# A selective scan with a feed-forward layer on eight cores: the last chunk's block sums over r*r moved among the squares of e, and six weight tiles loaded earlier

## The edit

The four sums over r\*r of the last chunk stand behind the squares of tiles 5, 7, 9 and 11, and the variance that they feed is taken behind tile 14 of e instead of tile 9. TensorE's sums follow three tiles behind its matmuls instead of two. All rest weights get new places: tiles 0 to 4 in unused slots of r, tile 5 in the buffer of e, tiles 6 to 10 in the two weight slots, 11 to 15 in the place of diagB. Tiles 0 to 5 are sent by SyncE in steps 100, 103, ..., 115; 6 to 15 by GpSimd behind the last step.

```diff
-S_WR = 100
+S_WR = (100, 103, 106, 109, 112, 115)
-ST_LAG = 2
+ST_LAG = 3
+SRR_LAST = (5, 7, 9, 11)
...
-def rest_at(kt):
-    return sum(NDT - PART[q] for q in range(4, kt))
+def rest_places():
+    sizes = [("r", 40), ("e", 8), ("w0", 16), ("w1", 16), ("d", 128)]
+    places, i, at = [], 0, 0
+    for kt in range(NKT):
+        n = NDT - PART[kt]
+        while at + n > sizes[i][1]:
+            i, at = i + 1, 0
+        places.append((sizes[i][0], at))
+        at += n
+    return places
+REST = rest_places()
+N_EARLY = sum(where in ("r", "e") for where, at in REST)
...
+    def w_rest_in(s, kt):
+        where, at = REST[kt]
+        flat = {"r": s.r_b[:, 12:22, :].rearrange("p s t -> p (s t)"),
+                "e": s.e_k[:].rearrange("p s t -> p (s t)"),
+                "w0": s.w_sl[:, 0, :, :].rearrange("p d k -> p (d k)"),
+                "w1": s.w_sl[:, 1, :, :].rearrange("p d k -> p (d k)"),
+                "d": s.diagB[:].rearrange("p k b n t -> p (k b n t)")}[where]
+        return flat[:, at * 128:(at + NDT - PART[kt]) * 128].rearrange(
+            "p (d k) -> p d k", k=128)
...
-            if c == LAST and st == S_WR:
-                s.load_w_rest(e, 0)
-                s.load_w_rest(e, 1)
+            for kt in range(N_EARLY):
+                if c == LAST and st == S_WR[kt]:
+                    s.load_w_rest(e, kt)
...
     def load_w_rest(s, e, kt):
         S = s.sem
-        if kt < 2:
+        where = REST[kt][0]
+        if where == "r":
             e.wait_ge(S["ffn_mm"], NCH * NKT)
             e.wait_ge(S["rt_in"], LAST * NDT * 16)
-        elif kt < 4:
-            e.wait_ge(S["part_mm"], NKT - 3 + kt)
+        elif where == "e":
+            e.wait_ge(S["et0"], LAST * NKT // 2 * 16)
+            e.wait_ge(S["et1"], LAST * NKT // 2 * 16)
+        elif where == "d":
+            e.wait_ge(S["b_mm"], NK)
         else:
-            e.wait_ge(S["b_mm"], NK)
+            e.wait_ge(S["part_mm"], NKT - 1 if where == "w0" else NKT)
...
         s.gpsimd_cmul(e, NK - 1)
-        for kt in range(2, NKT):
+        for kt in range(N_EARLY, NKT):
             s.load_w_rest(e, kt)
...
-            if kt == 2:
+            if kt == ST_LAG:
                 e.wait_ge(S["mrow_ev"], NCH)
                 e.matmul(s.ps_st, s.eye_b[:], s.zero_b[:], start=True,
                          stop=False, skip_group_check=True)
...
         for kt in range(NKT):
-            if kt < 2 * NTB and kt % 2 == 0:
-                s.scalar_srr(e, LAST, kt // 2)
             e.wait_ge(S["e_ev_v"], kt + 1)
             if kt >= 4:
                 e.wait_ge(S["st_mm"], kt - 3)
             act(s.prod[:, kt % 4, :], s.e_last(kt), AF.Square
                 ).then_inc(S["sq_l"], 1)
+            if kt in SRR_LAST:
+                s.scalar_srr(e, LAST, SRR_LAST.index(kt))
...
-            if kt == 9:
+            if kt == 14:
                 s.last_variance(e)
```

More of the change, by code:

```diff
@@ L43 @@
     "cmul", "u_h", "u",
-    "part_mm", "part_ev", "wr0", "wr1", "st_mm",
+    "part_mm", "part_ev", "st_mm",
     "et_l", "out_p", "x_l", "s_ev", "e_ev_v", "o_ev_p",
-) + tuple("wl%d" % kt for kt in range(2, 16))
+) + tuple("wr%d" % kt for kt in range(16))
 TP = (1, 3, 5)
@@ L300, in part_x @@
                 11: 10, 14: 12}[kt]
-    def w_rest(s, kt, dt):
[L304 to L323, removed]
+    def w_rest_in(s, kt):
[7 more added lines that the diff above has]
+            "p (d k) -> p d k", k=128)
+    def w_rest(s, kt, dt):
+        return s.w_rest_in(kt)[:, dt - PART[kt], :]
     def e_last(s, kt):
@@ L505, in load_w_rest @@
         S = s.sem
-        if kt < 2:
+        where = REST[kt][0]
+        if where == "r":
             e.wait_ge(S["ffn_mm"], NCH * NKT)
             e.wait_ge(S["rt_in"], LAST * NDT * 16)
-        elif kt < 4:
-            e.wait_ge(S["part_mm"], NKT - 3 + kt)
+        elif where == "e":
[3 more added lines that the diff above has]
+            e.wait_ge(S["b_mm"], NK)
         else:
-            e.wait_ge(S["b_mm"], NK)
+            e.wait_ge(S["part_mm"], NKT - 1 if where == "w0" else NKT)
         e.dma_start(out=s.w_rest_in(kt), in_=s.wbf_d[kt, :, PART[kt]:NDT, :]
-                    ).then_inc(S["wr%d" % kt if kt < 2 else "wl%d" % kt], 16)
+                    ).then_inc(S["wr%d" % kt], 16)
     def gpsimd_program(s, e):
@@ L1019, in ffn_rest @@
                 e.wait_ge(S["e_ev_v"], kt - 5)
-            e.wait_ge(S["wr%d" % kt if kt < 2 else "wl%d" % kt], 16)
+            e.wait_ge(S["wr%d" % kt], 16)
         for dt in range(first, end):
```

## The computation

```python
x_dbl = einsum('bld,kd->blk', x, x_proj_w)        # 128 dt ranks, 16 B, 16 C
delta = softplus(einsum('blr,dr->bld', x_dbl[..., :128], dt_proj_w) + dt_proj_b)
state = exp(delta * A) * state + delta * B * x     # scan over time
r     = x + (sum_n state * C + x * D_param)
z     = layernorm(r)
e     = einsum('bln,nk->blk', z, weight) * scale   # 2048 x 2048
# e is scaled to tanh(|e|) / |e|, then by min(0.99 / |o|, 1)
out   = layernorm(z + e)
```

## The kernel as it stood

| | |
|---|---|
| median of 3 runs | 1290.77 us (1289.91 to 1291.6) |
| the profiled execution | 1286.83 us, span 1285.3 us (core 0) |
| spans of the eight cores | 1274.0 to 1285.3 us |
| VectorE busy | 1190.1 us (93%), of it 862.1 + 281.1 us scans |
| ScalarE / GpSimd / TensorE busy | 989.8 / 958.3 / 940.7 us |
| last scan ends | 1212.1 us |
| normalisation of the last chunk begins | 1267.5 us |

### Profiler output for the unedited kernel

One profiled execution on the slowest core, in us unless ns is written; L12 is line 12 of the kernel. 1 busy time (PEld: TensorE's weight loads), 2 busy tenths in 40 slices (PEclk: granted clock), 3 DMA queues, 4 the chain that ended last, 5 costly groups with the idle time before them and its releaser, 6 DMA issues.

```text
span 1285.3 us, 27617 instructions; the slowest of 8 cores (1274.0 to 1285.3 us)
## 1 busy us (share of the span) xinstructions
PE 940.7 (73%) x8529; PEld 578.0 (45%) x8529; DVE 1190.1 (93%) x615; ACT 989.8 (77%) x1711; POOL 958.3 (75%) x656
## 2 busy tenths in 40 slices
PE   3456666766688996766688997667589998878852
PEld 1344444444445554444454554444355554445421
DVE  1999999999999999999999899999999999999725
ACT  1576766777677899899777698899877798999544
POOL 1976776667986676788996567788997666799932
PEclk9588888888899999888799899888889999998976
DMA  7487788665669974243659875435549965465855
GB/s 109 91 130 142 132 112 152 104 119 97 128 91 201 170 144 83 50 117 79 164 84 169 181 145 91 54 89 120 128 92 165 171 141 104 95 152 147 161 108 157
DMA packets 336430, 159.62 MB, mean 124 GB/s; under 512 B 311216, under 2 KB 319632, under 8 KB 334496
## 3 DMA queue, kind: packets, MB, share of 16 engines
q1 hardware_dynamic: 325680, 133.32, 53.1%
q0 software_dynamic: 10608, 24.55, 11.5%
HBM read 83.29 MB, written 25.23 MB: 84 GB/s over the span
## 4 chain that ended last, share of the span: by engine, by line
DVE 28%; ACT 24%; issue 23%; SPq 8%; POOL 6%; PE 6%; DMA 4%; ACTq 1%; DVEq 0%; POOLq 0%
DVE h L1534 27%; ACT dae_x L1162 11%; ACT dae_x L1160 6%; SPq L485 4%; POOL r_b L722 2%; SPq L440 2%; POOL g L618 2%; PE pa L861 1%; DMA x_b<-xT 1%; PE pb L929 1%; DMA uT<-u_b 1%; ACT delta L1149 1%; SPq L413 1%; DMA w_sl<-wbf 1%; ACT r_b L1199 1%
## 5 line engine op out<-in xcount | busy, mean ns | idle before, releaser
L1534 DVE TENSOR_TENSOR_SCAN h<-dae_x,state,pa 128x1024 bf16<-128x1024 f32 x384 | 862.1, 2321 | 15.1 <-PE pa L861 11.9
L618 POOL TENSOR_TENSOR g<-h,C_rep 128x1024 bf16<-128x1024 bf16 x320 | 678.0, 2126 | 231.7 <-DVE h L1534 223.4
L861 PE MATMUL pa<-diagB,uT 128*128 128x128 bf16 x4096 | 357.0, 232 | 257.8 <-DVE h L1534 236.1
L1160 ACT ACTIVATE dae_x<-delta,c_A 128x512 f32<-128x512 bf16 x512 | 367.2, 717 | 203.0 <-DVE h L1534 202.4
L861 PEld LDWEIGHTS pa<-diagB,uT 128*128 128x128 bf16 x4096 | 272.8, 103 | 446.4 <-issue 433.2
L1162 ACT ACTIVATE dae_x<-delta,c_A 128x511 f32<-128x511 bf16 x512 | 361.8, 707 | 0.0
L1534 DVE TENSOR_TENSOR_SCAN h<-dae_x,pa 128x1024 bf16<-128x1024 f32 x128 | 281.1, 2263 | 4.9 <-PE pa L861 4.4
L929 PE MATMUL pb<-r_b,w_sl 128*128 128x512 bf16 x768 | 199.1, 381 | 8.5 <-DMA w_sl<-wbf 8.5
L821 PE MATMUL pb<-g,eye_b 128*128 128x512 bf16 x320 | 134.3, 420 | 15.1 <-ACT r_b L1199 11.5
L823 PE MATMUL pb<-g,eye_b 128*128 128x512 bf16 x320 | 133.3, 416 | 0.0
L840 PE MATMUL pb<-diagC,hT 128*128 128x128 bf16 x1536 | 132.0, 235 | 0.8 <-DMA hT<-h 0.8
(11 more groups left out here) (176 smaller groups left out, 783.3 us busy)
## 6 DMA issues: line engine op xcount, KB each, us to landing
w_sl<-wbf SPq DMA_DIRECT2D x64, 512.0 KB, 4.4
x_b<-xT POOLq DMA_DIRECT2D x16, 512.0 KB, 9.2
wbf<-wsw POOLq DMA_DIRECT2D x16, 512.0 KB, 6.3
out<-r_b SPq DMA_DIRECT2D x8, 1024.0 KB, 4.3
C_rep<-bcscr SPq DMA_DIRECT2D x20, 256.0 KB, 4.4
out<-r_b POOLq DMA_DIRECT2D x4, 1024.0 KB, 5.7
hT<-h SPq DMA_TRANSPOSE x192, 3.5
out<-diagB SPq DMA_DIRECT2D x4, 512.0 KB, 5.2
```

The source lines that it names most:

```text
L618: e.tensor_tensor(s.g[:, g % NG, :, :], s.h[:, p, :, :], s.C_rep[:, GP.index(p), :, :], ALU.mult).then_inc(S["cmul"], 1)
L861: mm = e.matmul(s.ps_b[:, k % 2, n, tb * 128:(tb + 1) * 128], s.uT[:, j % 3, tb, :], s.diagB[:, p, tb, n, :], start=True, stop=True, skip_ ...
L1160: e.activation(s.dae_x[:, k % 3, 0, :], s.delta[:, j % 3, :], AF.Exp, scale=s.c_A[:, n:n + 1])
L1534: e.tensor_tensor_scan(s.h[:, p, :, :].rearrange("p n t -> p (n t)"), s.dae_x[:, k % 3, :, :].rearrange("p n t -> p (n t)"), s.ps_b[:, k % ...
```

## Expected

The prediction took the tail behind the last scan, a TensorE and ScalarE chain, as the bound: from 1232.89 its terms start the normalisation near 1257, not 1267.48, 10.5 us earlier, giving 1280.3 us, between 1276.5 and 1286.

## Timing with the edit

The edit saved 1.1% of the run time.

The kernel took 1273.03 us (median of 4 runs, from 1270.97) against 1290.34 us before (4 runs as well). The two medians lie 17.3 us apart; the ratio of the runs, by which this document goes, is 0.9885 with a 95% interval of 0.9857 to 0.9913, so 14.8 us less (1290.34 x 0.0115), between 11.2 and 18.5. The interval is wide: in one of the four runs two cores of one die had a granted clock of 0.87 and the run took 1280.07 us, while the other three lie within 2.2 us.

The account below looks back on a forecast made before the run.

Parts of the forecast that it names:

- the chains of TensorE and ScalarE: Tail behind the last scan: TensorE's work done by about 1246, ScalarE's block sums and squares by about 1245.
- TensorE goes on at about 1221.7 us instead of 1235.5: Tail: squares of tiles 0 to 5 need no transposed r, so TensorE continues at about 1221.7 without its 13.82 us stand.
- It then needs 24 us and is done by about 1246: TensorE in the tail: weight and mean matmuls 17 us, 13 groups of sums at about 0.55 us 7 us.
- The early loads gain nothing: Six weight loads leave the burst behind the scans; the forecast gave them no gain, keeping the transposed r at 1232.89.
- four block sums and six squares end 12.0 us later: ScalarE in the tail: from 1232.89, block sums of 2.1 us and squares of 0.6 us end at about 1245.
- Variance, last tile, its product and sums take 6.5 us: Tail after the block sums: variance some 3 us, then tile 15 with its product and sums another 3.5 us.
- The scalars behind them: Token scalars, the last piece of the tail ahead of the normalisation, were given 5.4 us.
- Sum: ScalarE's chain, variance, tile 15 and token scalars together: the normalisation starts near 1257 instead of 1267.48, 10.5 us earlier.
- The early loads cost nothing in the steps: Early weight loads are sent within steps where VectorE scans without a break, so they were charged nothing.
- The transposes of e could hold the normalisation up: Counter-case: transposes at 2.06 us hold normalisation until about 1265.5, early loads delay others 3 us; about 1292 us; slower 0.04.
- What follows the normalisation stays: End of the kernel, behind the start of the normalisation: it stays as it was.

## Review

### Why the prediction was right in direction and short by nearly a third

The forecast was 10.5 us less; measured were 14.8 us (11.2 to 18.5). **The main cause of the gain is that the tail's squares of e no longer wait for the transposed r.** Before, ScalarE had the first block sum over r\*r ahead of the first square, and TensorE, which sums the squares, stood 13.82 us until the transposes of r had landed; then it ran at half its clock for a while (3.15 us for seven matmuls, 1.67 after). With the block sums placed behind squares 5, 7, 9 and 11 it runs through. With this order alone, all weight loads as before, the kernel took 13.4 us less (0.9896, interval 0.9879 to 0.9912). With the early weight loads alone it took 1.9 us less (0.9985, 0.9972 to 0.9997).

**Two steps of the prediction failed, both to the low side.** It gave the early weight loads nothing, and it made the chains of TensorE and ScalarE too long. In the tail, from the end of the last scan to the start of the normalisation, the change gained 16.6 us (56.7 to 40.2, mean of eight cores). The early loads are 3.7 of that: with the order alone the tail takes 43.9 us. In the kernel's time the second step weighs more: the order alone, to which the forecast of 10.5 us belongs, already gave 13.4. The loads show little there: 1.9 us less alone, and the order with the early loads but the sums two tiles behind took 12.5 us less (9.4 to 15.6), no more than the order alone.

Point by point:

- *TensorE goes on at about 1221.7 us instead of 1235.5.* Right: in the trace after it goes on without a stand, and is busy 19.7 of the 20 us from 1220, against 6.2 before.
- *It then needs 24 us and is done by about 1246.* Too long: its last mean matmul started at 1241.1. A group of twelve sums was charged 0.55 us; in the chain of waits after it takes 0.28, eight times. **This step failed by size:** thirteen groups were charged 7 us and need under 4.
- *The early loads gain nothing.* **This step failed.** They take six of sixteen weight tiles out of the time in which the last transposes of r go through the same DMA engines (before, two of sixteen were out of it). The last nine transposes took 18.9 us before and 13.9 after (mean of eight cores), 17.9 with the order alone and 13.6 with the loads alone. Counted from the end of the last scan, the first block sum started 3.2 us earlier, on the profiled core at 1230.46 instead of the 1232.89 that the forecast began with (0.5 us of it because the last scan ended earlier on that core; 1232.89 is the start of the block sum, the last piece of r had landed at 1232.69). With the order alone TensorE still stood for 1.05 to 3.34 us at the sums of tile 6, whose square waits behind the first block sum, and on five of eight cores its granted clock fell to 0.50 there; with the loads moved too it does not stand there. The page "DMA: Bandwidth & Descriptors" of the Trainium skill, under "Queues, rings and completion order", says that each DMA engine takes packets from its queues in turn; the trace agrees in that transposes on SyncE's queue get faster when GpSimd's queue holds fewer loads, at 1.5 instead of 2.1 us each. The new places of the weights came with the new times, and no run takes the two apart.
- *From there four block sums and six squares end 12.0 us later.* Mis-sized: 10.8 us. The single durations were added up, 2.1 us and 0.6 us; in the trace a block sum and two squares come every 2.93 to 2.95 us, since each starts before the one ahead of it has ended.
- *Variance, last tile, its product and sums take 6.5 us.* Mis-sized: 4.9 us, from 1241.38 to 1246.28. The scalars behind them were right, 5.3 for 5.4.
- *Sum.* The terms add up to 1256.8 and the normalisation started at 1251.6. Of the 5.2 us between, 2.4 are the transposed r, 1.2 the block sums, 1.6 the piece from the variance to the sums. TensorE had to be as early: tile 14 of e, behind which the variance stands, was made by 1241.46, 0.2 us after the fourth block sum.
- *The early loads cost nothing in the steps.* Open, perhaps wrong by a microsecond or two. The reason given, that VectorE scans there without a break, does not hold: between 1130 and 1200 us, where the loads are sent, it was idle for 4.9 us before (mean of eight cores). It was idle for 6.0, 5.6 and 5.4 us in the three kernels with early loads and for 4.3 with the order alone; their last scans ended at 1210.0, 1208.0 and 1209.8 us, against 1207.7 before and 1207.8 with the order alone. That would explain why the loads save 4 us of the tail and so little of the time. But cores of one kernel differ by more than that, each kernel has one trace, and no run moved these loads to other steps: it is not shown.
- *The transposes of e could hold the normalisation up.* They did not: they took 1.45 us each, not 2.06, and the last was sent at 1248.4, 3.2 us ahead of the normalisation.
- *What follows the normalisation stays.* Nearly: 17.2 us to the end of the span before and 17.9 after, mean of eight cores; on the two profiled cores 17.8 and 19.8, which is why the profiled executions differ by 13.9 us and not by 15.9.

What sets the end of the tail now is TensorE's chain, with ScalarE's close to it. With the whole change the normalisation starts 40.0 us behind the last scan on six of eight cores, although on them the last block sum ends between 28.8 and 29.8 us behind it; and on all eight the variance starts 0.67 us behind the start of tile 14 of e, which waits for TensorE. The lag matters little: with the sums two tiles behind instead of three, the tail takes 41.0 us.

### What to carry to other kernels

When an engine in order has an item that waits for a late transfer, ask what stands behind it and for whom: moving the item behind work that is ready anyway took 13 us here without any engine having less to do. That nobody waits for a burst of loads does not make it free; ask which transfers on other queues it runs beside, and whether the path begins with one of them. Then check that what it saves in one stage arrives in the kernel's time: 4 us of the tail showed as at most 2 here. In a chain of short instructions take the distance from start to start from the trace; adding up durations gave 12.0 us for what took 10.8.

### What was not expected of the hardware

With the new order and the old loads TensorE stood at the sums of tile 6 on each core, and the length of the stand alone does not tell what its clock did next. Behind stands of 1.68, 2.15, 3.21, 3.33 and 3.34 us the granted clock fell to 0.50 (behind the first of them five matmuls took 2.29 us, against 1.24 ahead of it); behind 1.05, 1.34 and 1.91 us it stayed at 1.00, and five matmuls took 1.24. DMA transposes of the same size took from 1.34 to 2.33 us each, mean of the last nine on a core: 1.34 to 1.81 in the three kernels with ten loads beside them, 1.87 to 2.33 in the two with fourteen.
